# Two of eight quads of gathered rows summed raw by TensorE, six scaled by ScalarE and added by VectorE

### What is the reference?

```python
gathered = jax.vmap(lambda table, idx: table[idx], in_axes=(0, 1), out_axes=1)(emb, xi)  # (2048, 32, 496)
e = gathered * xv[:, :, None]
s = jnp.sum(e, axis=1)
qi = 0.5 * (s * s - jnp.sum(e * e, axis=1))
h = jax.nn.relu(xv @ W1 + b1)                # (2048, 1024)
x = jnp.concatenate([qi, h], axis=1)
return x @ W2 + b2                           # (2048, 1)
```

### What was edited?

The third and the seventh quad of each block (numbers 2 and 6) are no longer scaled and added. TensorE multiplies each of their gathers, raw, by a 128x32 matrix that holds the samples' values where `own_sample` holds ones, and the product starts or joins the sums in `sum_ps`; these matrices are made once, in four VectorE instructions. ScalarE squares these quads gather by gather straight from the raw rows, with the value as the activation's scale. ScalarE scales the other six quads, the first among them; VectorE's product is gone, and its sums per block are five where they were seven. The squares of quads 0 and 1, and of 4 and 5, are taken in pairs, those of 3 and 7 alone. VectorE's instructions stand in a new order, at most one sum and one weighing of squares per quad.

```diff
     deep = quads // 2
     all_quads = blocks * quads
-    adds = quads - 1
-    def scales(n):
-        return n - (n + quads - 1) // quads
+    by_tensor = (2, 6)
+    wide = [s for s in range(quads) if s not in by_tensor]
+    adds = len(wide) - 1
+    def wide_before(n):
+        return n // quads * len(wide) + sum(s < n % quads for s in wide)
+    def tensor_before(n):
+        return n - wide_before(n)
+    def adds_with(n):
+        i, s = divmod(n, quads)
+        return i * adds + max(wide.index(s), 1)
+    square_of = {2: 1, 0: 2, 1: 2, 3: 3, 6: 4, 4: 5, 5: 5, 7: 6}
+    def squared_with(n):
+        return n // quads * max(square_of.values()) + square_of[n % quads]
     lines = blocks * GROUPS
     assert per * quads == fields and gathers == blocks * in_block and dim <= 512
+    assert wide[0:2] == [0, 1] and wide[-1] == quads - 1
     assert lines <= P and halves == 2 and deep == 4 and slots % 2 == 0 and deep % 2 == 0
     with ExitStack() as ctx:
...
         own_sample = sb("own_sample", [P, COLS])
         own_group = sb("own_group", [P, GROUPS])
+        weights = sb("weights", [P, blocks, len(by_tensor), GROUPS, COLS])
         gathered = sb("gathered", [P, slots, GROUPS, dim])
...
         setup = sem("setup")
         index_ready = sem("index_ready")
         own_sample_ready = sem("own_sample_ready")
+        weights_ready = sem("weights_ready")
+        rows_summed = sem("rows_summed")
         fetched = [sem(f"fetched{s}") for s in range(slots)]
         last_fetched = [sem(f"last_fetched{half}") for half in range(pairs)]
         scaled = sem("scaled")
-        first_scaled = sem("first_scaled")
         last_scaled = sem("last_scaled")
         squared = sem("squared")
         last_squared = sem("last_squared")
...
                     n = i * quads + s
                     if n >= slots:
-                        i_of, s_of = divmod(n - slots, quads)
-                        pool.wait_ge(squared, (n - slots) // 2 + 1)
-                        pool.wait_ge(added, i_of * adds + max(s_of, 1))
+                        pool.wait_ge(squared, squared_with(n - slots))
+                        if (n - slots) % quads in by_tensor:
+                            pool.wait_ge(rows_summed, tensor_before(n - slots + 1))
+                        else:
+                            pool.wait_ge(added, adds_with(n - slots))
                     for j in range(GROUPS):
                         g = i * in_block + s * GROUPS + j
                         arrival = last_fetched[j // pairs] if n == all_quads - 1 else fetched[n % slots]
...
                 return nc.scalar.activation(squares[:, s // deep, kept, groups],
                                             gathered[:, held, groups], ACT.Square)
+            def square_rows(n, j):
+                i, s = n // quads, n % quads
+                g = i * in_block + s * GROUPS + j
+                return nc.scalar.activation(squares[:, s // deep, s % deep, j], gathered[:, n % slots, j],
+                                            ACT.Square, scale=values[:, g:g + 1])
             def square_sums(i):
                 act.wait_ge(summed, i + 1)
                 if i > 0:
...
                 nc.scalar.activation(sum_squared[:], sum_ps[:, 0:dim],
                                      ACT.Square).then_inc(sum_squared_ready, 1)
+            def place_free(n):
+                if n >= quads:
+                    act.wait_ge(normed, n // deep - 1)
+            def square_scaled(n, count):
+                place_free(n)
+                act.wait_ge(scaled, wide_before(n + count))
+                square(n, count, slice(0, GROUPS)).then_inc(squared, 1)
             act.wait_ge(values_loaded, 16)
-            def square_pair(n):
-                if n % deep == 0 and n >= quads:
-                    act.wait_ge(normed, n // deep - 1)
-                if n % quads == 0:
-                    act.wait_ge(first_scaled, n // quads + 1)
-                act.wait_ge(scaled, scales(n + 2))
-                square(n, 2, slice(0, GROUPS)).then_inc(squared, 1)
             for n in range(all_quads - 1):
                 i, s = n // quads, n % quads
-                if s > 0:
-                    act.wait_ge(fetched[n % slots], (n // slots + 1) * 16 * GROUPS)
+                act.wait_ge(fetched[n % slots], (n // slots + 1) * 16 * GROUPS)
+                if s in by_tensor:
+                    place_free(n)
+                    for j in range(GROUPS):
+                        last = square_rows(n, j)
+                    last.then_inc(squared, 1)
+                else:
                     for j in range(GROUPS):
                         last = scale(n, j)
                     last.then_inc(scaled, 1)
-                if n % 2 == 1 and n > 2:
-                    square_pair(n - 3)
-                if s == 4 and i > 0:
+                if s == 3 or s == 7:
+                    square_scaled(n - 3, 2)
+                elif s == 5 or (s == 1 and i > 0):
+                    square_scaled(n - 2, 1)
+                if s == 1 and i > 0:
                     square_sums(i - 1)
-            square_pair(all_quads - 4)
-            act.wait_ge(scaled, scales(all_quads - 1))
-            square(all_quads - 2, 1, slice(0, GROUPS)).then_inc(squared, 1)
+            square_scaled(all_quads - 4, 2)
             for half in range(pairs):
                 act.wait_ge(last_fetched[half], 16 * pairs)
                 of = slice(half * pairs, (half + 1) * pairs)
...
         @block.tensor
         def _(pe):
+            def sum_rows(n, j):
+                i, s = n // quads, n % quads
+                return nc.tensor.matmul(sum_ps[j * COLS:(j + 1) * COLS, 0:dim],
+                                        weights[:, i, by_tensor.index(s), j], gathered[:, n % slots, j],
+                                        start=(s == by_tensor[0]), stop=False, tile_position=(0, j * COLS))
             def sum_fields(i, j):
                 return nc.tensor.matmul(sum_ps[j * COLS:(j + 1) * COLS, 0:dim], own_sample[:],
-                                        added_up[:, i % 2, j, :], start=True, stop=True,
+                                        added_up[:, i % 2, j, :], start=False, stop=True,
                                         tile_position=(0, j * COLS))
             def late_squares(n):
...
                     last = nc.tensor.matmul(hidden_ps[:, h, :], value_rows[:, i * P:(i + 1) * P],
                                             w1_b1[:, h * 512:(h + 1) * 512], start=True, stop=True)
                 last.then_inc(hidden_ready, 1)
+                if i == 0:
+                    pe.wait_ge(weights_ready, GROUPS)
+                else:
+                    pe.wait_ge(sum_squared_ready, i)
+                for s in by_tensor:
+                    n = i * quads + s
+                    pe.wait_ge(fetched[n % slots], (n // slots + 1) * 16 * GROUPS)
+                    for j in range(GROUPS):
+                        last = sum_rows(n, j)
+                    last.then_inc(rows_summed, 1)
                 if i + 1 < blocks:
-                    if i > 0:
-                        pe.wait_ge(sum_squared_ready, i)
                     pe.wait_ge(added, (i + 1) * adds)
                     for j in range(GROUPS):
                         last = sum_fields(i, j)
                     last.then_inc(summed, 1)
             pe.wait_ge(hidden_used, blocks)
             for n in range(all_quads - deep, all_quads - 1):
-                pe.wait_ge(squared, n // 2 + 1)
+                pe.wait_ge(squared, squared_with(n))
                 late_squares(n)
-            pe.wait_ge(sum_squared_ready, blocks - 1)
             for j in range(GROUPS):
                 pe.wait_ge(added, blocks * adds - 1 + j + 1)
                 last = sum_fields(blocks - 1, j)
...
                 i, s = n // quads, n % quads
                 if n > 1:
-                    dve.wait_ge(added, i * adds + s - 1)
+                    dve.wait_ge(added, adds_with(n) - 1)
                 if s == quads - 1 and i > 1:
                     dve.wait_ge(summed, i - 1)
             def add_quad(n):
-                i, s = n // quads, n % quads
-                if s == 0:
-                    g = i * in_block
-                    dve.wait_ge(fetched[n % slots], (n // slots + 1) * 16 * GROUPS)
-                    quad = gathered[:, n % slots]
-                    nc.vector.tensor_tensor(quad, quad, values[:, g:g + GROUPS].unsqueeze(2).to_broadcast(
-                        [P, GROUPS, dim]), ALU.mult).then_inc(first_scaled, 1)
-                else:
-                    if s == 1:
-                        dve.wait_ge(first_scaled, i + 1)
-                    dve.wait_ge(scaled, scales(n + 1))
+                if n % quads in wide[1:]:
+                    dve.wait_ge(scaled, wide_before(n + 1))
                     may_add(n)
                     add(n, slice(0, GROUPS)).then_inc(added, 1)
...
             dve.wait_ge(rows_known, 2 * per)
```

(39 more changed lines are left out.)

### Where does the old version spend its time?

One profiled execution on the slowest core, in us unless ns is written; L12 is line 12 of the kernel. 1 busy time (PEld: TensorE's weight loads), 2 busy tenths in 40 slices (PEclk: granted clock), 3 DMA queues, 4 the chain that ended last, 5 costly groups with the idle time before them and its releaser, 6 DMA issues.

```text
span 740.7 us, 2311 instructions
## 1 busy us (share of the span) xinstructions
PE 96.9 (13%) x222; PEld 24.4 (3%) x222; DVE 583.1 (79%) x474; ACT 504.9 (68%) x531; POOL 532.8 (72%) x524
## 2 busy tenths in 40 slices
PE   2002030300203011030110302003020030300305
PEld 0000000000000000000000000000000000000001
DVE  4378788879887888687886878868788787887878
ACT  0785877678587767848677485774867767667783
POOL 6778777777877777677677776777767777676750
PEclk9999999999999999999999999999999999999997
DMA  6776766667676676657666576665766767667560
GB/s 204 194 203 168 205 185 193 186 185 203 165 204 185 183 201 172 187 163 191 167 172 188 162 193 166 172 188 159 195 168 173 202 168 194 165 181 203 158 173 2
DMA packets 33683, 131.92 MB, mean 178 GB/s; under 512 B 8641, under 2 KB 8769, under 8 KB 33634
## 3 DMA queue, kind: packets, MB, share of 16 engines
q0 software_dynamic: 32768, 130.06, 63.9%
q1 hardware_dynamic: 800, 1.31, 0.6%
q10 hardware_dynamic: 98, 0.40, 0.2%
HBM read 131.72 MB, written 0.01 MB: 178 GB/s over the span
## 4 chain that ended last, share of the span: by engine, by line
DVE 37%; issue 27%; POOL 21%; another core or an unknown queue 12%; ACT 1%; DMA 1%; PE 1%; DVEq 0%; POOLq 0%
POOL gathered L178 21%; DVE running_ps L349 19%; DVE squares L340 10%; DVE added_up L349 3%; DVE gathered L370 3%; DVE weighted L326 1%; DMA gathered<-emb,index_rows 1%; ACT gathered L194 1%; PE sum_ps L248 1%; ACT squares L200 0%; DMA index_raw<-index 0%; DVE weighted_hidden L413 0%; ACT sum_squared L207 0%; DVEq L362 0%
## 5 line engine op out<-in xcount | busy, mean ns | idle before, releaser
L178 POOL DMA_INDIRECT gathered<-emb,index_rows x512 | 531.3, 1038 | 183.2 <-issue 153.8
L194 ACT ACTIVATE gathered<-gathered,values 128x496 f32<-128x496 f32 x448 | 280.3, 695 | 204.6 <-DMA gathered<-emb,index_rows 185.3
L340 DVE SCALAR_TENSOR_TENSOR squares<-squares,w_ps 128x1984 f32<-128x1984 f32 (+1 forms) x128 | 276.9, 2166 | 5.3 <-issue 5.2
L349 DVE SCALAR_TENSOR_TENSOR running_ps<-gathered,running_ps 128x1984 f32<-128x1984 f32 x80 | 178.2, 2227 | 91.4 <-remote 60.0
L200 ACT ACTIVATE squares<-gathered 128x3968 f32<-128x3968 f32 (+1 forms) x66 | 223.9, 3394 | 0.1
L248 PE MATMUL sum_ps<-added_up,own_sample 128*32 128x496 f32 x128 | 32.5, 1026 | 598.3 <-issue 592.9
L267 PE MATMUL hidden_ps<-w_b,value_rows 33*128 33x512 f32 x64 | 60.4, 1097 | 10.5 <-DVE value_rows L392 10.5
L413 DVE SCALAR_TENSOR_TENSOR weighted_hidden<-hidden_ps,w_all 128x1024 f32<-128x1024 f32 x16 | 19.6, 1225 | 37.3 <-remote 32.1
L349 DVE SCALAR_TENSOR_TENSOR running_ps<-gathered 128x1984 f32<-128x1984 f32 x16 | 35.7, 2232 | 7.3 <-ACT gathered L194 7.3
L349 DVE SCALAR_TENSOR_TENSOR added_up<-gathered,running_ps 128x1984 f32<-128x1984 f32 (+1 forms) x19 | 35.8, 1893 | 6.6 <-remote 6.0
L370 DVE TENSOR_TENSOR gathered<-gathered,values 128x1984 f32<-128x1984 f32 x16 | 35.5, 2221 | 0.9 <-DMA gathered<-emb,index_rows 0.9
(11 more groups left out here) (28 smaller groups left out, 9.6 us busy)
## 6 DMA issues: line engine op xcount, KB each, us to landing
gathered<-emb,index_rows POOLq DMA_INDIRECT x512
w_all<-w SPq DMA_DIRECT2D x1, 760.0 KB
values<-value SPq DMA_DIRECT2D x1, 256.0 KB, 3.0
value_rows<-value_t ACTq DMA_DIRECT2D x1, 256.0 KB
index_raw<-index SPq DMA_DIRECT2D x1, 240.0 KB, 4.3
w_b<-w ACTq DMA_DIRECT2D x1, 128.0 KB
index_raw<-index SPq DMA_DIRECT2D x1, 16.0 KB, 2.6
w_b<-b ACTq DMA_DIRECT2D x1, 4.0 KB
```

The costliest lines, as they stand in the source:

```text
L178: nc.gpsimd.indirect_dma_start(out=gathered[:, n % slots, j, :], out_offset=None, in_=emb, in_offset=bass.IndirectOffsetOnAxis(ap=index_ro ...
L194: return nc.scalar.mul(rows_of_one, rows_of_one, values[:, g:g + 1])
L340: return nc.vector.scalar_tensor_tensor(of, of, -0.5, w2_ps[:, 0:dim].unsqueeze(1).to_broadcast([P, quads_of.stop - quads_of.start, dim]), ...
L349: return nc.vector.scalar_tensor_tensor(added_up[:, i % 2, groups] if s == quads - 1 else sums, gathered[:, n % slots, groups], 1.0, gathe ...
```

### How fast was the old version?

| | |
|---|---|
| median of three executions | 737.49 us (736.71 to 740.18) |
| profiled execution, its own time | 742.46 us |
| its span | 740.7 us |
| VectorE (DVE) busy | 583.1 us, 79% |
| GpSimd (POOL) busy | 532.8 us, 72% |
| ScalarE (ACT) busy | 504.9 us, 68% |
| TensorE (PE) busy | 96.9 us, 13% |
| transfers of the gathers | 130.06 MB, 63.9% of 16 DMA engines |
| granted TensorE clock, mean | 0.994 |
| chain that ended last | DVE 37%, issue 27%, POOL 21%, unknown 12% |

### Did it help?

Run time went up by 1.0%.

Ten executions of the kernel after took 743.82 to 756.36 us, median 745.35; beside them ten of the kernel before took 736.71 to 740.18, median 737.63. The ratio is 1.0105, with a 95% interval of 1.0076 to 1.0133: the change costs 1.05%. The profiled execution took 746.47 us for a span of 744.7; the one before took 742.46 for 740.7. So the two traces hold 4.0 us of the 7.7. One execution of the ten, the one of 756.36 us, was in the chip's slower state, and the ratio leaves it out.

A forecast was written before the change was run, and what follows sets the result against it. The prediction took the issue of gathers on GpSimd as the bound: start 4.4, gathers 640, first sums 29, weights 4, waits 10, tail 16 make 703 us of span; the median lies about 3 us under it, so 700 us, range 687 to 718.

The forecast's parts named there:

- the waits for slots: GpSimd's waits for free slots, 29 us before: with less work on VectorE most should go, 10 us kept.
- start 4.4: First term of the sum: the start of the span, 4.4 us.
- undisturbed gathers 640: GpSimd's 512 gathers, each 0.94 us with the next 0.30 us later, need 640 us.
- gathers held back by sums and by the making of the new matrices 33: GpSimd's gathers beside VectorE's work: first sums cost 29 us, the new weights about 4 us once.
- tail 16: From the last gather's issue to the end: 23.5 us before, 16 expected with less backlog on VectorE.
- the first sum: VectorE's first sum in a block stays and holds back the gather beside it by 1.84 us, 29 us in all.
- The way to a slower kernel that the forecast had named: TensorE holds raw slots, awaiting the last block's squared sums; GpSimd waits 4 us more per block, 750 us; slower: chance 0.04.
- The product's collisions: VectorE's product of each block's first quad delays a gather; removing it saves about 1 us per block, 16 us.

### Why the forecast of 700 us was wrong

The kernel took 745.35 us, 1.05% more than the 737.63 of before. The step that failed is the one on the waits for slots: the forecast had GpSimd wait less, 10 us in place of 29, because VectorE had less to do, and it waited more. What is not "issue" in its idle time went from 29 to 56 us, and idle times over 0.35 us, by what they last above the usual 0.30, from 25.9 to 60.7 us. Most of this, 52 us in seven waits, was for semaphore updates of TensorE that came up to 29 us after its matmuls. And 700 us was out of reach for these gathers in this order and six slots: alone they take 715.3 us.

**The sum, term by term.** The forecast added up start 4.4, undisturbed gathers 640, gathers held back by sums and by the making of the new matrices 33, waits 10 and tail 16, 703 us of span; the tail is the time from the end of the last gather's issue to the end. The trace of the kernel after has, in the same order, 4.4, 637, 16.5, 60.7 and 23.4 us, with 2.5 in small gaps, 744.7 in all. So the waits are 51 us above the forecast and the tail 7, and the gathers held back are 16 us below it, for the first sum held back only eleven gathers, by 14 us.

**Slots did not come free earlier.** The forecast looked at how busy the engines would be and not at whose semaphore frees a slot. The raw quads' slots are freed by TensorE. In every second block its update of `rows_summed` came 28 to 29 us after the modelled end of the third quad's matmuls, and GpSimd waited 7.2 to 7.9 us for it, seven times. And `hidden_ready` came 13.5 to 15.7 us late, on which VectorE stood still for 15 to 17 us, its squares came late, and GpSimd waited another 2.1 to 2.8 us five times. The way to a slower kernel that the forecast had named, raw slots held by TensorE, is the right place; its reason, a wait for the squared sums of the last block, is not what the trace shows: in the block at 418 us the third quad's matmuls, which come behind that wait, end at 428.5, 21 us before GpSimd begins to wait for the slot. Its 4 us per block were too many: the waits grew by 34.8 us in all, 2.2 per block. Nor does its 750 us follow from its own terms: 703 and 64 for 16 blocks, 7.5 for the tail and 19 for the old waits are 794 us of span.

**The product's collisions are real, but their removal paid nothing.** The forecast gave 1 us per block, 16 us. In the kernel before, 33 gathers took over 1.0 us, 47.3 us more than usual in all, and but for the very first each ran beside the product or the first sum. In the kernel after the excess fell to 16.5 us, and GpSimd's waits beyond the usual 0.30 us rose from 25.9 to 60.7. With the product's move alone, from VectorE to ScalarE, the two went to 13.9 and 59.5 us and the kernel took 742.7 us, 0.7% more than before. There the waits are for ScalarE: 27 of the 30 over 0.6 us end 0.26 us after an update that ScalarE gave 2.0 to 5.7 us late. In the kernel before it is 14 of 16, with updates 2.2 to 4.9 us late. With one ScalarE instruction per quad in place of four in the kernel before, which leaves three quarters of the rows with a wrong value, ScalarE's updates were in time, the waits fell to 3.6 us, and the kernel took 728.7 us.

The Trainium skill, SBUF — State Buffer, "Who interferes with whom", says that a VectorE instruction with two SBUF inputs contends with a GpSimd instruction that reads SBUF. The traces agree: 1.93 and 2.78 us for the gathers beside the product and the first sum, against 0.94. It adds, as an inference, that tensor_tensor takes only the read side of the shared ports while the writing of descriptors needs the write side; here gathers that ran beside such an instruction ended 0.9 to 2.0 us late.

**The gathers have a floor that the forecast did not know.** It took 0.94 + 0.30 us per gather from undisturbed ones. The same 512 gathers alone, with ScalarE and TensorE without a program, take 715.3 us. They start 1.25 us apart until 240 us and 1.40 us apart from there to the end, and with half of the bytes they take 715.8. So of the time of before at most some 22 us were there to be had, and the forecast spent 37. But this floor is not seen at work in the kernel after. Alone, GpSimd slows when it is 28 us ahead of a pace of 1.40 us per gather, and with one scale per quad at 24 us; in the kernel before it was never over 11.4 us ahead, in the kernel after never over 5.2, and in both no gather but the first took between 1.0 and 1.2 us. The 47.3 us of stretched gathers before and 48.8 in the gathers alone are alike by chance: there it is 33 gathers, nearly all held back by 0.9 to 2.0 us, here 321 that take some 0.15 us more.

**What makes it slower and not equal: VectorE's stops at the hidden product.** With VectorE's hidden product six quads later, where the update has long come, the kernel took 739.99 us: 5.4 of the 7.7 us, and not to be told from before. With three quarters of the raw matmuls left out it took 738.1. Each of these two edits alone brings the kernel back to 738 to 740 us, which speaks for a loss that needs both the added work on TensorE and a wait of VectorE right behind it; neither brings it below the time of before. Of the 7.6 us that the span of the first is shorter, 6.0 lie in the tail.

**The tail did not shrink.** The forecast had 23.5 us go to 16. It stayed 23.4, for VectorE had stood 16.2 us at the last hidden product until 707.4. With that product later the tail was 17.4 us, so this term was right but for the stop.

**What stays open.** Why GpSimd slows to 1.40 us per gather once it is 24 to 28 us ahead, and why updates of TensorE come up to 29 us late and those of ScalarE up to 8, is not settled. That the late updates and the 1.40 us have one cause was not shown. For it: the seven long waits end 90.1 to 90.4 us apart, which is 64 gathers at 1.41 us, and end at the same times within 1 us when VectorE's hidden product is moved. Against it: holding GpSimd back to 1.29 us per gather left three of the seven long waits and brought one of 13.4 us, and the kernel took 748.4 us; and with one scale per quad the kernel ran 25 us ahead and hardly waited. It was also not shown that no other order of these gathers, or more slots, could go below 715 us; it is what they take in this order and in six slots.

### What carries over to other kernels?

Before counting an engine's gaps as gain, run its work alone and to full length: here the pace of the first 240 us is not that of the rest, and the floor of 715 us lies above the forecast of 700. When a saving returns as a wait of the same size, read which update each wait ends on, and how late that update is. And before a buffer's release moves to another engine, read how late that engine's updates come in the trace, not how busy it is; put what waits for them well behind.

### What was not expected of the hardware?

- The gathers alone slow from 1.25 to 1.40 us at 240 us into the run, after about 190, for whole rows and for half rows alike (203 against 182 GB/s, and 101 against about 91). With the other engines at work and one scale per quad the change comes at 473 us, after 352 gathers. In both GpSimd is then 24 to 28 us ahead of one gather per 1.40 us.
- In the kernel before, most of ScalarE's updates of `scaled` and `squared` come 1 to 7 us after the recorded ends from about 226 us on, though they came within 0.01 us till then, and those late updates stand on a grid of 0.70 us for over 200 us. With one instruction per quad on ScalarE, in place of four, they were in time, and that kernel took 728.7 us. VectorE's recorded updates came within 0.02 us in the kernel before.
- When GpSimd is done early, the last results still come late: with its last issue at 696.2 us VectorE and ScalarE waited until 722.8 for matmuls that had ended, by the trace's model, at 709.7.
